# Neighbour sums from bytes of the counts, shared weights split tile by tile, and gate and up moved ahead in a graph layer with a mixture of experts

## What was changed

The counts are read as bytes: ScalarE makes three parts of a tile's counts, the upper byte times 256, the lower byte, and the whole count, and the passes are upper with z's high half, lower with z's high half, whole with z's low half. VectorE's subtraction of halves of the counts goes away. Each part has one buffer (before: two buffers of each of two halves), and each pass has a semaphore of its own. The turn of a finished row and its logits are set between the passes of the sum two tiles on. The high halves of the shared weights lie in the room of the one-hots of the count, so that they can be made during the neighbour sums: one piece per tile on ScalarE, its low half on VectorE, none on GpSimd. Gate and up of tiles 0 and 1 are issued around the last tile's turn, ahead of the first `prefix`; `down(0)` then comes before `prefix(1)`. On VectorE the last router is behind `hidden(0)` and `choose(0)`, and the sums of the exponentials are behind `table_rows(0)`.

```diff
             wsg_lo = sb_middle("wsg_lo", [P, DC, 2 * D], F32R)
-            sb_middle("middle_gap", [P, 2 * NPAD + 2 * E], F32)
-            hsh_hi = sb_middle("hsh_hi", [P, DC, P], F32R)
-            hsh_lo = sb_middle("hsh_lo", [P, DC, P], F32R)
-            sb_middle("middle_gap2", [P, ZONE - DC * 2 * D - 2 * NPAD - 2 * E - 2 * D], F32)
+            wsg_hi = sb_middle("wsg_hi", [P, DC, 2 * D], F32R)
+            sb_middle("middle_gap", [P, D], F32)
+            xT_hi, xT_lo = (sb_middle(n, [P, DC, P], F32R) for n in ("xT_hi", "xT_lo"))
+            tt_lo_even = sb_middle("tt_lo0", [P, DC, P], F32R)
...
-            c_hi, c_lo = ([halves.enter_context(nc.sbuf_tensor(f"c_{part}{b}", [P, NT, P], F32R)) for b in range(2)]
-                          for part in ("hi", "lo"))
+            c_part = [halves.enter_context(nc.sbuf_tensor(f"c_{part}", [P, NT, P], F32R))
+                      for part in ("upper", "lower", "whole")]
+        with ExitStack() as chosen:
+            hsh_hi, hsh_lo = (chosen.enter_context(nc.sbuf_tensor(n, [P, DC, P], F32R)) for n in ("hsh_hi", "hsh_lo"))
+            hot_e, hot_s = (chosen.enter_context(nc.sbuf_tensor(n, [P, TOPK, E], F32)) for n in ("hot_e", "hot_s"))
+            hot_lo, hot_hi = (chosen.enter_context(nc.sbuf_tensor(n, [P, TOPK, P], F16)) for n in ("hot_lo", "hot_hi"))
+            empty = chosen.enter_context(nc.sbuf_tensor("empty", [P, 2 * E], F32))
+            sg, hsh = (chosen.enter_context(nc.sbuf_tensor(n, [P, D], F32)) for n in ("sg", "hsh"))
...
-            for c in range(DC):
-                pool.wait_ge(s_gh, c + 1)
-                g.tensor_tensor(wsg_lo[:, c, :], wsg[:, c, :], wsg_hi[:, c, :].bitcast(F32), ALU.subtract).then_inc(s_gl, 1)
-            for c in range(0, DC, 2):
-                pool.wait_ge(s_dh, c // 2 + 1)
-                g.tensor_tensor(wd_lo[:, c:c + 2, :], wsd[:, c:c + 2, :], wd_hi[:, c:c + 2, :].bitcast(F32), ALU.subtract
-                                ).then_inc(s_dl, 1)
-
...
-            def neigh(w):
-                pe.wait_ge(s_cl, w + 1)
-                if w >= 2:
+            def neigh_pass(w, p):
+                pe.wait_ge(s_cp[p], w + 1)
+                if w >= 2 and p == 0:
                     pe.wait_ge(s_h, w - 1)
                 for q in range(NT):
                     if w == 0 and q == NT - 1:
-                        pe.wait_ge(s_zl, NT)
-                    for p, (i, j) in enumerate(((c_hi, z_hi), (c_hi, z_lo), (c_lo, z_hi))):
-                        m = T.matmul(ps[:, 5 + w % 2, :], i[w % 2][:, q, :], j[:, q, :],
-                                     start=(q == 0 and p == 0), stop=(q == NT - 1 and p == 2))
-                m.then_inc(s_ag, 1)
-
-            def t_route(w):
-
+                        pe.wait_ge(s_zl if p == 2 else s_zh, NT)
+                    m = T.matmul(ps[:, 5 + w % 2, :], c_part[p][:, q, :], (z_hi, z_hi, z_lo)[p][:, q, :],
+                                 start=(q == 0 and p == 0), stop=(q == NT - 1 and p == 2))
+                m.then_inc(s_ag if p == 2 else s_pass[p], 1)
+
+            def neigh(w):
+                for p in range(3):
+                    neigh_pass(w, p)
+
+            def t_turn(w):
                 pe.wait_ge(s_t, w + 1)
                 turn(3, tw, s_tT)
+
+            def t_project(w):
                 pe.wait_ge(s_tTc, w + 1)
                 if w >= 2:
                     pe.wait_ge(s_lgc, w - 1)
-                project(ps[:, 4 - 2 * (w % 2), 0:E], t_t[:, w, :].rearrange("p (c m) -> p c m", c=DC), rw, s_lg)
+                project(ps[:, 4 + 3 * (w % 2), 0:E], t_t[:, w, :].rearrange("p (c m) -> p c m", c=DC), rw, s_lg)
...
-                t_route(w)
-                neigh(w + 2)
+                t_turn(w)
+                neigh_pass(w + 2, 0)
+                t_project(w)
+                neigh_pass(w + 2, 1)
+                neigh_pass(w + 2, 2)
...
-            t_route(NT - 2)
-            pe.wait_ge(s_gl, DC)
-            gate_(0, 0)
-            up_(0, 0)
-            t_route(NT - 1)
...
+            t_turn(NT - 2)
+            pe.wait_ge(s_gl, DC)
+            gate_(0, 0)
+            t_project(NT - 2)
+            up_(0, 0)
+            t_turn(NT - 1)
+            gate_(1, 1)
+            t_project(NT - 1)
+            hidden_T(0)
+            up_(1, 1)
             pe.wait_ge(s_cst, 13)
             pe.wait_ge(s_lgc, NT)
 
             T.matmul(ps[:, 5, 0:P], zero_h[:, :], zero_h[:, :], start=True, stop=False, skip_group_check=True)
-
-            def shared(w, par, first=False):
-                if not first:
-                    gate_(w, par)
-                    hidden_T(w - 1)
-                    up_(w, par)
-                prefix(w)
-                if not first:
-                    down(w - 1)
-                    table(w - 1)
-
-            shared(0, 0, True)
-            shared(1, 1)
+            prefix(0)
+            down(0)
+            prefix(1)
+            table(0)
...
-            def count_high(w):
-                if w == 0:
+            def count_part(w, p):
+                if w == 0 and p == 0:
                     act.wait_ge(s_cc, NG + 1)
                     act.wait_ge(s_gd, 1)
-                if w >= 2:
-                    act.wait_ge(s_ag, w - 1)
-                A.activation(c_hi[w % 2][:, :, :], counts[:, :, w * P:(w + 1) * P], ACT.Copy).then_inc(s_ch, 1)
+                if w:
+                    act.wait_ge((*s_pass, s_ag)[p], w)
+                cells = counts[:, :, w * P:(w + 1) * P]
+                if p == 2:
+                    A.activation(c_part[p][:, :, :], cells, ACT.Copy).then_inc(s_cp[p], 1)
+                else:
+                    octets = cells.bitcast(U8).rearrange("p q (n o) -> p q n o", o=2)[:, :, :, 1 - p]
+                    A.activation(c_part[p][:, :, :], octets, ACT.Copy, scale=(256.0, 1.0)[p]).then_inc(s_cp[p], 1)
...
+            count_part(0, 0)
             act.wait_ge(s_zp, NT)
-            count_high(0)
             z_high(NT - 1)
-            count_high(1)
-            def roots(w):
-                for j, st in enumerate((st1, st2)):
-                    act.wait_ge(s_var, 2 * w + j + 2)
-                    A.activation(st[:, 9:10], st[:, 8:9], ACT.Sqrt).then_inc(s_sqrt, 1)
-
-            for w in range(NT - 2):
-                roots(w)
-                count_high(w + 2)
-                keep_t(w)
-            for w in range(NT - 2, NT):
-                roots(w)
-            keep_t(NT - 2)
+            count_part(0, 1)
+            count_part(0, 2)
+            for p in range(3):
+                count_part(1, p)
+
+            def root(w, j):
+                st = (st1, st2)[j]
+                act.wait_ge(s_var, 2 * w + j + 2)
+                A.activation(st[:, 9:10], st[:, 8:9], ACT.Sqrt).then_inc(s_sqrt, 1)
...
-            act.wait_ge(s_gu, 16)
-            act.wait_ge(s_ag, NT)
-            for c in range(DC):
-                A.activation(wsg_hi[:, c, :], wsg[:, c, :], ACT.Copy).then_inc(s_gh, 1)
-            keep_t(NT - 1)
-
-            act.wait_ge(s_lgc, NT)
-            A.activation(flat(gates[:, :, :]), flat(logits[:, :, :]), ACT.Exp).then_inc(s_exp, 1)
-            A.activation(flat(ex6[:, :, :]), flat(ex6[:, :, :]), ACT.Exp).then_inc(s_exp, 1)
+            def shared_high(k):
+                if k < DC:
+                    if k == 0:
+                        act.wait_ge(s_gu, 16)
+                        act.wait_ge(s_deg, 1)
+                    A.activation(wsg_hi[:, k, :], wsg[:, k, :], ACT.Copy).then_inc(s_gh, 1)
+                else:
+                    c = 2 * (k - DC)
+                    if c == 0:
+                        act.wait_ge(s_dn, 16)
+                    A.activation(flat(wd_hi[:, c:c + 2, :]), flat(wsd[:, c:c + 2, :]), ACT.Copy).then_inc(s_dh, 1)
+
+            for w in range(NT - 2):
+                root(w, 0)
+                count_part(w + 2, 0)
+                if w < DC + DC // 2:
+                    shared_high(w)
+                else:
+                    stage(w - DC - DC // 2, w - DC - DC // 2)
+                root(w, 1)
+                count_part(w + 2, 1)
+                keep_t(w)
+                count_part(w + 2, 2)
+            root(NT - 2, 0)
+            root(NT - 2, 1)
+            keep_t(NT - 2)
+            root(NT - 1, 0)
...
-            stage(1, 1)
-
-            act.wait_ge(s_t, NT)
             silu(0)
-
-            act.wait_ge(s_dn, 16)
-            for c in range(0, DC, 2):
-                A.activation(flat(wd_hi[:, c:c + 2, :]), flat(wsd[:, c:c + 2, :]), ACT.Copy).then_inc(s_dh, 1)
+            root(NT - 1, 1)
+            keep_t(NT - 1)
             silu(1)
             hidden_T(0)
+
+            act.wait_ge(s_lgc, NT)
+            A.activation(flat(gates[:, :, :]), flat(logits[:, :, :]), ACT.Exp).then_inc(s_exp, 1)
+            A.activation(flat(ex6[:, :, :]), flat(ex6[:, :, :]), ACT.Exp).then_inc(s_exp, 1)
...
-            def count_low(w):
-                dve.wait_ge(s_ch, w + 1)
-                if w >= 2:
```

(87 more changed lines are left out.)

## What the kernel has to compute

```python
deg = jnp.maximum(jax.ops.segment_sum(jnp.ones(dst.shape, jnp.float32), dst, num_segments=1250), 1.0)
x = x + gnn(_layernorm(x), src, dst, deg)
x = x + ffn(_layernorm(x))

def gnn(x, edge_src, edge_dst, deg):          # 1250 nodes, 20000 edges, 512 wide
    neigh_sum = jax.ops.segment_sum(x[edge_src], edge_dst, num_segments=n)
    h = x @ W_self.T + (neigh_sum / deg[:, None]) @ W_neigh.T + bias
    h = (h - mean(h)) * rsqrt(var(h) + 1e-5)
    return h * gamma + beta

def ffn(x):                                    # 2 shared experts, 64 routed ones, top 6, capacity 234
    router_logits = x @ router_w.T + bias
    shared_out = sum_e(silu(x @ shared_w_gate[e].T) * (x @ shared_w_up[e].T) @ shared_w_down[e].T) / 2
    topk_p, topk_i = top_k(softmax(router_logits), 6)      # then normalised
    # each expert takes its first 234 tokens: silu(gate) * up, down, scaled, added back at the token
    return shared_out + sparse
```

## Where the time went without the edit

| What | Before |
| --- | --- |
| median time | 871.25 us |
| profiled execution: time, span | 873.44 us, 871.7 us |
| PE, DVE, ACT, POOL busy in the span | 87%, 76%, 56%, 36% |
| 220 to 240 us (neighbour sums): PE, DVE busy; granted clock | 18.16 us, 17.57 us; 1.00 |
| 240 to 260 us: PE, DVE, POOL busy; granted clock | 3.54 us, 16.20 us, 9.26 us; 0.56 |
| 260 to 280 us: PE, DVE, POOL busy; granted clock | 12.99 us, 10.57 us, 4.87 us; 0.76 |
| 300 to 310 us (shared experts): PE, DVE busy; granted clock | 9.99 us, 9.00 us; 1.00 |
| one split of a 128x1024 weight piece in the experts: ACT high, DVE low | 1.075 us, 1.220 us |
| one split of a 128x1024 weight piece of the shared experts: ACT high, POOL low | 1.045 us, 2.336 us |

### One profiled run, no edit

The page is one execution under the profiler, slowest core; times in us unless marked ns, Lnnn a source line. Parts: engine busy times, 40 slices in busy tenths (PEclk is TensorE's granted clock), DMA queues, the critical chain, the costliest instruction groups (busy, mean ns, idle before and its releaser), DMA issues.

```text
span 871.7 us, 15550 instructions
## 1 busy us (share of the span) xinstructions
PE 757.7 (87%) x3719; PEld 603.6 (69%) x3720; DVE 665.1 (76%) x1406; ACT 489.4 (56%) x875; POOL 314.6 (36%) x212
## 2 busy tenths in 40 slices
PE   3799998998926999829999999999999999999970
PEld 2477766776725777627777888877788878888750
DVE  7899986888876999836897777687886788687920
ACT  6888841211224111216887786687776787777830
POOL 1000000000042000033866676576755667665630
PEclk9699998999957999959999999999999999999995
DMA  9200037000062000035899999899988999898736
GB/s 313 91 0 2 1 59 208 25 25 25 24 227 102 25 24 36 24 120 165 271 349 309 324 289 305 222 281 311 348 292 240 251 314 319 249 325 269 212 37 128
DMA packets 56398, 155.65 MB, mean 179 GB/s; under 512 B 12957, under 2 KB 13085, under 8 KB 55520
## 3 DMA queue, kind: packets, MB, share of 16 engines
q1 hardware_dynamic: 34336, 118.14, 36.8%
q0 software_dynamic: 22016, 37.00, 20.6%
HBM read 141.39 MB, written 35.30 MB: 203 GB/s over the span
## 4 chain that ended last, share of the span: by engine, by line
PE 49%; DVE 7%; issue 5%; ACT 2%; DMA 1%; DVEq 1%; POOLq 1%; ACTq 0%; POOL 0%
PE ps L774 36%; PE ps L609 8%; DVE w_lo L1530 3%; PE ps L767 2%; PE ps L787 1%; ACT w_hi L1007 1%; DMA xn<-t_rows,tokidx 1%; DVEq L98 1%; DMA odd_sums<-t_t,tokidx 0%; ACT xt_hi L1012 0%; PE ps L597 0%; PE ps L723 0%; DVE hh L1545 0%; POOLq L515 0%; DVE zone L1435 0%
## 5 line engine op out<-in xcount | busy, mean ns | idle before, releaser
L1530 DVE TENSOR_TENSOR w_lo<-wbufs,w_hi 128x1024 fp32r<-128x1024 f32 x192 | 229.0, 1220 | 7.6 <-issue 3.4
L1007 ACT ACTIVATE w_hi<-wbufs 128x1024 fp32r<-128x1024 f32 x192 | 190.2, 1075 | 0.0
L485 POOL DMA_INDIRECT xn<-t_rows,tokidx x91 | 133.7, 1469 | 150.4 <-issue 123.6
L774 PE MATMUL ps<-w_hi,xt_hi 128*128 128x512 f32 x364 | 149.0, 409 | 10.9 <-DVE w_lo L1530 10.8
L774 PE MATMUL ps<-w_hi,xt_lo 128*128 128x512 f32 x364 | 142.5, 392 | 0.0
L774 PE MATMUL ps<-w_lo,xt_hi 128*128 128x512 f32 x364 | 142.3, 391 | 0.0
L489 POOL DMA_INDIRECT out<-t_t,tokidx x49 | 87.5, 1785 | 66.2 <-ACT t_t L1028 45.0
L1536 DVE TENSOR_TENSOR xt_lo<-ps,xt_hi 128x512 fp32r<-128x512 f32 x91 | 62.0, 688 | 60.3 <-ACT xt_hi L1012 60.1
L1028 ACT ACTIVATE t_t<-ps,kept 128x512 f32<-128x512 f32 x91 | 62.6, 688 | 64.8 <-PE ps L774 64.3
L489 POOL DMA_INDIRECT odd_sums<-t_t,tokidx x42 | 72.3, 1722 | 60.7 <-issue 39.9
L774 PEld LDWEIGHTS ps<-w_hi,xt_hi 128*128 128x128 f32 x364 | 68.6, 189 | 29.6 <-DVE w_lo L1530 13.1
(11 more groups left out here) (224 smaller groups left out, 1424.1 us busy)
## 6 DMA issues: line engine op xcount, KB each, us to landing
wbufs<-expert_w SPq DMA_DIRECT2D x64, 1536.0 KB, 9.9
odd_sums<-zrows SPq DMA_DIRECT2D x10, 256.0 KB
xs<-beta POOLq DMA_DIRECT2D x1, 2560.0 KB, 28.0
t_rows<-zone SPq DMA_DIRECT2D x10, 256.0 KB, 2.0
out<-xs SPq DMA_DIRECT2D x10, 256.0 KB, 2.0
out<-odd_sums POOLq DMA_DIRECT2D x1, 2560.0 KB, 15.2
xs<-x SPq DMA_DIRECT2D x1, 2304.0 KB
zone<-shared_gu SPq DMA_DIRECT2D x1, 2048.0 KB, 11.8
```

The costliest lines, as they stand in the source:

```text
L485: g.indirect_dma_start(gx[h][e % U], None, t_dram, listed(e, h), bounds_check=N - 1, oob_is_err=False).then_inc(done, 16)
L774: m = T.matmul(ps[:, bank, :], a[i][:, c, :], b[j][:, column + c * D:column + (c + 1) * D], start=(c == 0 and p == 0), stop=(c == chunks - ...
L1007: A.activation(w_hi[s % 2][:, cols], wbuf[s][:, cols], ACT.Copy).then_inc(e_wh, 1)
L1530: V.tensor_tensor(w_lo[s % 2][:, cols], wbuf[s][:, cols], w_hi[s % 2][:, cols].bitcast(F32), ALU.subtract).then_inc(e_wd if part == 2 else ...
```

## On the chip

New time over old: 0.9755, so faster.

The changed kernel takes 850.9 us (median, 850.09 to 852.16). Against 872.36 us, the median of four runs of the kernel before, that is a ratio of 0.9755 (95% interval 0.9733 to 0.9777): 2.4% faster. The profiled execution took 852.16 us with a span of 850.4 us; the span before was 871.7 us, so 21.3 us are to be found.

A forecast was written before the change was run, and what follows sets the result against it. The prediction took VectorE to set the pace of the neighbour sums, with TensorE mostly waiting behind them until the first down. Start 5, loop 3.5 and tail 17, less 4 given back, made 21.5 us saved: 849.5 us, range 845 to 856.

The forecast's parts named there:

- VectorE sets the pace of the neighbour sums: In the neighbour sums VectorE was said to set the pace: 9.8 us a tile, 1.49 us of it the counts' low half.
- The loop's term: In the neighbour sums VectorE loses 1.49 us eight times but takes six weight splits of about 1.22 us: some 3.5 us gained.
- The start: Before the first neighbour sum: the byte part can be ready before z, so the first tile begins about 5 us earlier.
- The tail: From tile 8's row to the first down projection: 46.2 us before, about 29 us left, 17 less.
- gate and up of two tiles fill the time of the last tile: In the tail: these TensorE projections occupy the last tile's time, one of the reasons given for the 17 us gain.
- The 4 us given back: Behind the tail: some 4 us return, since prefix(1) is now behind down(0) and TensorE restarts at half clock.
- GpSimd out of VectorE's way: In the tail: GpSimd no longer runs beside VectorE, one of the reasons for the 17 us, without a size of its own.
- The strongest way to a slower kernel: In the neighbour sums: stride-two byte reads at five times 1.26 us on ScalarE, 16 us a tile, about 899 us; slower 0.03.

## Review

### Why the prediction was right, and where it wasn't

The forecast was 849.5 us, faster, and the kernel took 850.9 us. The gain has two main causes. VectorE set the pace of the neighbour sums, and the count by bytes takes a subtraction of 1.49 us per tile off it. Behind the sums TensorE waited for the low halves of the shared weights, which are now made during the sums. With the count by bytes alone the kernel took 855.55 us; with the weights split early on top of that 842.22 us; with the new order of the tail (gate and up of tile 1 ahead of prefix(0), the first down projection ahead of prefix(1)) on top of both 850.9 us. So, by the medians, from 871.25 us the bytes and their passes gain 15.7 us, the early split gains 13.3 us, and the new order loses 8.7 us. By the ratios to the kernel before, timed beside each (0.9799, 0.9652, 0.9755), it is 17.5, 12.8 and 9.0 us. Of the bytes' part, tile 0 begins 5.6 us earlier, the eight tiles behind it take 10.2 us less, and the tail up to the first down 2.2 us less. The parts hold along this path only: with the weights split late the new order loses 4.8 us (860.35 us instead of 855.55 us).

- **VectorE sets the pace of the neighbour sums: right.** With the counts as halves again, and the rest of the change kept, the kernel took 864.74 us, and the row of tile 8 ended 11.4 us later, near the eight subtractions of 1.49 us (VectorE's last operation on that row is meant by its end here and below). The loop's term, forecast as 3.5 us net of the weights' six low halves, came out as 4.1 us: row of tile 8 9.45 us earlier, of which 5.39 us are tile 0's earlier start. The forecast's own figures, eight times 1.49 us less six times 1.22 us, make 4.6 us; it gives no reason for taking 3.5 us.
- **The start, forecast as 5 us: right in size, wrong in its reason.** Tile 0 begins at 148.24 us instead of 153.63 us. The forecast put this down to the byte part, which can be ready before z is. With high and low halves but the passes one after the other it began at 148.40 us: the first pass needs only the high half, which was early enough. With the bytes it is beta's transfer that releases tile 0, after 0.65 us of waiting, so a still earlier first sum would gain no more here.
- **The tail, forecast as 17 us less from tile 8's row to the first down and 4 us given back: near in sum, wrong in its parts.** It was 19.0 us shorter (27.22 us instead of 46.21 us behind tile 8's row), and 5.0 us were given back by the second down. But the forecast counted among the gains that gate and up of two tiles fill the time of the last tile. With the tail in the old order and the splits early the first down came 24.44 us behind that row, and the kernel took 842.22 us. Gate and up of tile 0 fill the last tile's time in either order, once the weights are there; bringing those of tile 1 ahead of prefix(0) (TensorE's count of the earlier tokens of each expert, for which VectorE waits to place tile 0) leaves TensorE with nothing to do while VectorE places tile 0. It then stands 9.39 us, and the down behind it takes 5.5 us at a granted clock of 0.50 instead of 3.1 us in the old order.
- **The 4 us given back: the mechanism was right.** prefix(1) behind the first down held VectorE for 5.12 us. With prefix(1) alone put ahead the second down came 3.7 us earlier behind tile 8's row; the kernel took 849.49 us, too near to 850.9 us to prove a gain in time. Of the new order's 7.7 us at the second down 4.0 us are then left. 2.8 us of them lie ahead of the first down: VectorE waits 1.72 us for the last logits (0.60 us in the old order) and 2.14 us for prefix(0) (not at all in the old order), both behind gate and up of tile 1 in TensorE's queue. The other 1.3 us lie behind it, where six matmuls of the first down are still 0.43 us apart instead of 0.23 us. What else separates 849.49 us from 842.22 us comes after the second down and was not traced to a cause.
- **GpSimd out of VectorE's way, counted as a gain: a small share, read from traces only.** With the count by bytes alone two VectorE operations ahead of the first down took 1.24 and 2.21 us beside GpSimd, instead of 0.23 and 0.17 us with the weights split early, and TensorE waited 2.28 us for the chain that they stand in. From this some 2 to 3 us of the early split's 13.3 us are this share, an estimate; no run took it out alone. The rest is when the low halves are made. On GpSimd too, one per tile during the sums, they gave 848.93 us, no more than with VectorE making them. With the splits late on GpSimd and the new order TensorE waited 17.02 us for them, and the kernel took 860.35 us.
- **After the second down some 2 us more were given back, which the forecast left out.** The lead falls from 23.4 us at the second down (271.75 us instead of 295.19 us) to 21.3 us at the end. One part shows at the first expert: its first twelve matmuls took 4.72 us instead of 3.48 us, with a granted clock of 0.55 from 366 to 373 us instead of 0.70 from 389 to 395 us. With the tail in the old order they took 4.72 us as well, so the new order isn't the reason. What made the clock come back later there wasn't tried.
- **The strongest way to a slower kernel, byte reads five times as dear on ScalarE, didn't occur:** a part from every second byte took 1.26 us, like the whole counts.

The forecast's figure owes something to luck, errors that cancelled: the start, the loop and the tail together came out 2.9 us larger than forecast, and what was given back 3.1 us larger. It knew the waits of the new tail, but it took the old tail's length for the price of the old order, though most of that length was the late split.

### What to carry to other kernels

When several edits to one tail are timed together, let a run of each without the others split the sum: here a gain of 29 us hid a loss of 8.7 us. Work moved ahead of a serial chain on another engine is only gained if something is left to run beside the chain. Keep the short operation that releases the other engine (here prefix) ahead of the long one, and the long independent ones for the wait; the whole old order, which does both, was worth 8.7 us, and prefix(1) alone 3.7 us at the second down. And an operand that can be prepared long before its use is worth preparing there even on the engine that sets the pace, if its use stands at a stage where everything else waits for it: in the old order 6.6 us more in the loop bought a tail that is 19.5 us shorter.

### What the runs showed of the hardware that I had not expected

- ScalarE reads every second byte of a tile, 128x1280, in 1.26 us, the same as whole 16-bit values.
- A VectorE scalar_tensor_tensor on one element per partition, 0.22 us elsewhere, took 1.07 us beside GpSimd and ended 0.01 us after GpSimd's 2.40 us piece. Beside the other five pieces it took 0.68 to 1.20 us and ended 0.01 to 0.03 us after them: the whole rest of the piece was waited out each time.
- After 9.39 us without work TensorE ran the twelve matmuls of the first down at a granted clock of 0.50, one per 0.43 us; without that pause, in the old order, they ran at a granted clock of 1.00, one per 0.23 us.
